# Loads of x and of the weights shared between the queues of SyncE and ScalarE

### What does this kernel compute?

```python
def _gn(v, G=32, eps=1e-05):
    g = v.reshape(B_, H_, W_, G, C_ // G)
    m = jnp.mean(g, axis=(1, 2, 4), keepdims=True)
    s = jnp.var(g, axis=(1, 2, 4), keepdims=True)
    return ((g - m) / jnp.sqrt(s + eps)).reshape(v.shape)

qkv = (x @ w_qkv.T).reshape(B, T, N, 3, H, hd)
...
attn = jnp.einsum('bhnqd,bhnkd->bhnqk', q, k) * scale
attn = jnp.where(causal_mask, -jnp.inf, attn)
attn = jax.nn.softmax(attn, axis=-1)
out = jnp.einsum('bhnqk,bhnkd->bhnqd', attn, v)
out = jnp.transpose(out, (0, 3, 2, 1, 4)).reshape(B, T, N, C)
return out @ w_proj.T + b_proj
...
x = x + _L0_conv_ref(_gn(x), L0_conv_w_qkv, L0_conv_w_proj, L0_conv_b_proj)
```

### What was edited?

The odd pieces of x and the weights q and p are issued by ScalarE on its own queue, ahead of its other work; the even pieces, the weights k and v and the bias stay with SyncE. Semaphores and all that waits for them stay as they are.

```diff
+        def load_piece(eng, i):
+            at = slice(PIECE_AT[i], PIECE_AT[i + 1])
+            eng.dma_start(x_all[:, at], x[:, at]).then_inc(x_loaded[i], 16)
+
+        def load_w(eng, kind):
+            n = KINDS.index(kind)
+            eng.dma_start(w_raw[:, n, :, :], w[:, n, :, :]).then_inc(w_loaded[kind], 16)
+
...
         @block.sync
         def _(sp):
-            for i in range(PIECES):
-                at = slice(PIECE_AT[i], PIECE_AT[i + 1])
-                sp.dma_start(x_all[:, at], x[:, at]).then_inc(x_loaded[i], 16)
-            for kind in "kqvp":
-                n = KINDS.index(kind)
-                sp.dma_start(w_raw[:, n, :, :], w[:, n, :, :]).then_inc(w_loaded[kind], 16)
+            for i in range(0, PIECES, 2):
+                load_piece(sp, i)
+            for kind in "kv":
+                load_w(sp, kind)
             sp.dma_start(b_in[:, :], b_proj).then_inc(b_loaded, 16)
...
+            for i in range(1, PIECES, 2):
+                load_piece(act, i)
+            for kind in "qp":
+                load_w(act, kind)
             act.wait_ge(cleared, 1)
             act.activation(warm[:, :], zero[:, :], ACT.Exp)
```

### What did one profiled run look like?

One profiled execution on the slowest core, in us unless ns is written; L12 is line 12 of the kernel. 1 busy time (PEld: TensorE's weight loads), 2 busy tenths in 40 slices (PEclk: granted clock), 3 DMA queues, 4 the chain that ended last, 5 costly groups with the idle time before them and its releaser, 6 DMA issues.

```text
span 130.0 us, 3863 instructions; the slowest of 8 cores (127.1 to 130.0 us)
## 1 busy us (share of the span) xinstructions
PE 107.6 (83%) x1645; PEld 96.5 (74%) x1645; DVE 75.3 (58%) x166; ACT 52.2 (40%) x96; POOL 58.7 (45%) x59
## 2 busy tenths in 40 slices
PE   0010096999499999999999999999999999999990
PEld 0010042698398898989899999999999999897990
DVE  1086897689503355837465464646367768877242
ACT  4064300597555817435563436664431413121000
POOL 6069920106200297637373737272727364671000
PEclk9999999999959999999999999999999999999999
DMA  3999999900000000000000000000000022004053
GB/s 79 233 291 303 313 320 325 326 20 0 0 0 5 15 0 5 3 5 0 5 5 0 5 0 5 0 8 0 5 0 5 0 92 95 8 0 187 17 230 131
DMA packets 3377, 9.88 MB, mean 76 GB/s; under 512 B 512, under 2 KB 1440, under 8 KB 3360
## 3 DMA queue, kind: packets, MB, share of 16 engines
q1 hardware_dynamic: 3360, 9.64, 23.1%
HBM read 7.18 MB, written 2.41 MB: 74 GB/s over the span
## 4 chain that ended last, share of the span: by engine, by line
PE 69%; DMA 10%; DVE 8%; SPq 5%; ACT 4%; issue 2%; POOL 0%; DVEq 0%; ACTq 0%
PE acc L330 25%; PE acc L325 18%; PE acc L327 14%; DMA x_all<-in_x 10%; PE o_bank L361 7%; PE s_bank L343 6%; SPq L267 5%; ACT w_hi L449 3%; DVE x_lo L546 2%; DVE w_lo L525 1%; DVE raw L533 1%; DVE pT_pair L495 1%; DVE mv L537 1%; ACT k_pair L420 1%; DVE x_all L508 1%
## 5 line engine op out<-in xcount | busy, mean ns | idle before, releaser
L612 POOL TENSOR_TENSOR probs<-probs,peak 128x384 f32<-128x384 f32 (+1 forms) x13 | 10.8, 832 | 29.4 <-DVE peak L478 29.4
L619 POOL TENSOR_TENSOR p_pair<-probs,inv_pair 128x768 f32<-128x768 f32 (+1 forms) x13 | 19.3, 1482 | 8.3 <-DVE inv_pair L487 5.9
L476 DVE TENSOR_TENSOR probs<-s_bank,mask 128x384 f32<-128x384 f32 (+1 forms) x13 | 7.2, 556 | 22.6 <-PE s_bank L343 22.6
L330 PE MATMUL acc<-x_hi,w_hi 128*128 128x384 f32 (+2 forms) x72 | 17.8, 356 | 2.2 <-ACT k_pair L420 1.8
L420 ACT ACTIVATE k_pair<-acc,k_bias,parity 128x384 f32<-128x384 f32 (+1 forms) x24 | 14.8, 675 | 7.2 <-PE acc L330 4.7
L330 PE MATMUL acc<-x_hi,w_lo 128*128 128x384 f32 (+2 forms) x72 | 17.3, 350 | 0.0
L330 PE MATMUL acc<-x_lo,w_hi 128*128 128x384 f32 (+2 forms) x72 | 17.2, 348 | 0.0
L533 DVE BATCH_NORM_STATS2 raw<-x_all 128x6 f32<-128x384 f32 (+5 forms) x22 | 11.9, 595 | 7.2 <-DMA x_all<-in_x 7.2
L330 PEld LDWEIGHTS acc<-x_hi,w_hi 128*128 128x128 f32 x72 | 13.2, 193 | 3.7 <-ACT k_pair L420 2.6
L625 POOL TENSOR_TENSOR x_all<-x_all,v_bias 128x384 f32<-128x384 f32 (+1 forms) x13 | 13.2, 1015 | 3.0 <-ACT x_all L411 3.0
L411 ACT COPY x_all<-acc 128x384 f32<-128x384 f32 (+1 forms) x13 | 6.2, 480 | 20.4 <-PE acc L325 20.4
(11 more groups left out here) (60 smaller groups left out, 176.3 us busy)
## 6 DMA issues: line engine op xcount, KB each, us to landing
w_raw<-in_w SPq DMA_DIRECT2D x4, 576.0 KB, 14.7
x_all<-in_x SPq DMA_DIRECT2D x3, 576.0 KB, 7.3
out<-x_all SPq DMA_DIRECT2D x3, 576.0 KB, 2.8
x_all<-in_x SPq DMA_DIRECT2D x2, 512.0 KB, 11.8
x_all<-in_x SPq DMA_DIRECT2D x1, 624.0 KB, 10.6
out<-x_all SPq DMA_DIRECT2D x3, 208.0 KB, 1.9
x_all<-in_x SPq DMA_DIRECT2D x2, 256.0 KB, 12.2
x_all<-in_x SPq DMA_DIRECT2D x1, 240.0 KB, 12.5
```

Source lines behind the costliest of these rows:

```text
L330: mm = pe.matmul(dst, ws[wi][:, KINDS.index(kind), k, e * P:(e + 1) * P], xs[xi][:, k, last - n:last], **flags)
L612: pool.tensor_tensor(p, p, peak[0:n, t % 2, :].unsqueeze(2).to_broadcast([n, H, T]), ALU.subtract).then_inc(shifted, 1)
L619: pool.tensor_tensor(p_pair[t % 2][0:n], probs[t % 2][0:n].unsqueeze(2).to_broadcast([n, H, PAIR, T]), inv_pair[0:n, t % 2].unsqueeze(3).t ...
```

### What were the times without the change?

| What | Value |
|---|---|
| time, median of 3 runs | 130.91 us (130.83 to 131.32) |
| profiled execution, its own time | 131.79 us |
| span of its slowest core (core 5) | 130.0 us |
| spans of cores 0 to 7 | 129.8, 127.4, 128.4, 127.1, 128.0, 130.0, 127.3, 128.7 us |
| mean granted TensorE clock of cores 0 to 7 | 0.987, 1.000, 0.987, 1.000, 0.987, 0.987, 1.000, 1.000 |
| busy share, core 5 | PE 83%, PEld 74%, DVE 58%, POOL 45%, ACT 40% |
| chain that ended last | PE 69%, DMA 10%, DVE 8%, SP's queue 5%, ACT 4% |

### Did it help?

The kernel now needs 1.1% more time.

| | kernel before | after the change |
|---|---|---|
| time, median of 4 runs | 130.87 us (130.74 to 131.32) | 132.38 us (132.30 to 132.51) |
| ratio | | 1.011, 95% interval 1.0078 to 1.0142 |
| span of the slowest core, one execution of each | 130.0 us | 130.5 us |
| first weight scaled, mean of the cores, same execution | 23.63 us | 24.15 us |
| first weight scaled, latest core, same execution | 24.45 us | 24.64 us |

The kernel became 1.5 us slower. In a second comparison the ratio was 1.0101 (1.0064 to 1.0139). Medians from here on are of undisturbed runs. The profiled executions took 131.79 us before, which is the upper group, and 132.30 us after the change, so the two traces are only 0.5 us apart.

A forecast was written before the change was run, and what follows sets the result against it. The kernel was taken to wait for x until about 24 us; a 1.2 us later end of the statistics passes to the end, giving 132.0 us, range 130.4 to 133.4, with about 1 us either way for TensorE's clock beside it.

The forecast's parts named there:

- a later end of the group norm's statistics: VectorE, before the products: statistics of pieces 4 to 11 end later, 22.7 instead of 21.15 us, taken as 1.2 us.
- TensorE's clock: Core 5, clock 0.51 at 35.3 to 38.5 us: another idle phase removes or adds a stretch, about 1 us either way.
- the second queue brings no bandwidth: Loads of x: the 16 DMA engines are already full with one queue, so only the order of landing changes.
- the pieces of x land in pairs: Loads of x: engines serve both queues in turn; VectorE idles for a pair's first piece, then has two to do.
- the key weights land at about 24 us at the latest: Weight loads: key weights by about 24 us, later ones ahead of use, so only the statistics' delay passes to the end.

The follow-up runs named there:

- the upper group: No edit: the slower runs of the kernel before in the longer comparisons, at 131.4 to 132.1 us; its other group ran at 130.3 to 131.2 us.

### Why was the prediction right in the sign and size, and where its sum was wrong?

- The forecast was 132.0 us with 130.4 to 133.4 as range; 132.38 us was measured. That the two lie so close is in good part luck: the forecast put 1.2 us on a later end of the group norm's statistics, which cost 0.2 to 0.5 us, and nothing in its sum on TensorE's clock, which cost about 1 us.
- The main cause of the loss is TensorE's clock. In its first busy stretch TensorE idles 1.8 us ahead of the last query product, and on some cores its granted clock is then 0.5 (1.2 GHz) for some 3 us. With this gap filled by two matmuls on zeros, the kernel before took 130.81 us and the changed one 131.12 us, side by side. So only 0.3 us (0.5 us by the ratios) of the measured 1.5 us is left. The profiled executions fit: the slowest core has the clock stretch in both, and they are 0.5 us apart, 131.79 and 132.30 us.
- That the second queue brings no bandwidth was right: over 2 to 22 us the mean of the eight cores is 294 GB/s before and after.
- That the pieces of x land in pairs, so that VectorE falls behind with their statistics, was right in kind: on core 0 it works without a wait for data from 17.06 us on. The Trainium skill ("DMA: Bandwidth & Descriptors", section "Queues, rings and completion order") says that each DMA engine takes turns between the queues that it has work for. The first two pieces agree: on core 0 VectorE began the first at 8.29 us instead of 6.12, and the second was there by the time that it had done the first.
- The term that was mis-sized is that delay of 1.2 us. It counted from pieces 4 and 5 both landing at 16.7 us, less 0.3 us for a higher rate. The trace of the kernel before already spoke against this: on core 5 VectorE went from piece 4 to piece 5 at 16.00 us without a wait, so with one queue piece 5 had landed by then, and the same sum from there gives 0.8 us. After the change VectorE began piece 4 on core 0 at 15.79 us and found piece 5 ready behind it, and the statistics ended 0.6 us later than before on that core. Over the cores the first weight was scaled 0.5 us later in the mean, 0.2 us later on the latest core, which sets the time, and 0.2 us earlier on core 5, from which the delay was worked out.
- That the key weights land at about 24 us at the latest, so that nothing else delays, was wrong on core 7: they came at 24.55 us and held ScalarE for 0.2 us after the reciprocal deviation was ready.
- The clock was put beside the sum as about 1 us "either way". It had a side, and a stretch costs more: a core without it needs 104.3 us from its first scaled weight to its end, one with it 105.9. In one execution each, two of eight cores had it before and five after the change; in a second of the changed kernel one core had it, and that run took 131.60 us. What counts is whether a late core has it. In the longer comparisons 22 of 40 runs of the kernel before lie at 131.4 to 132.1 us, where the sum for a core with the stretch puts them; all 13 of the changed kernel lie above the 131.1 us that it gives for the latest core without one.
- A later start does not cost 1.5 us by itself: with one queue and VectorE waiting for pairs, the latest core started 0.2 us later than in the changed kernel, TensorE's gap was 1.55 us instead of 1.83, no core of its trace had the stretch, and it took 130.66 us, 0.6% less than the kernel before beside it.
- Why the change brings the stretch to more cores is shown in part. The statistics now end in one burst, and the matmuls on zeros that they release lie closer to the group sums: from the first of them to the sums it is 5.8 to 6.1 us after the change and 6.4 to 7.2 before, on every core. TensorE idled ahead of the sums for 0.3 to 1.2 us after the change (0.3 to 1.4 in a second trace) and for 0.9 to 2.1 us before. In these three traces 6 of 7 cores that idled 0.33 to 0.64 us there had the late stretch, 2 of 15 that idled 0.68 to 1.56 us, and neither of the two (both before) that idled about 2 us, where the clock fell early, at 22 to 26 us, without cost. That is a relation between cores and not a proof.
- What runs ahead of the gap does decide the loss: with two of the matmuls on zeros left out the idle time was 2.9 to 3.1 us, the early products ran slowly in otherwise idle time, the later gap shrank to at most 1.3 us, and the changed kernel took 130.89 us, as long as the kernel before beside it (130.90). This run shortens the gap itself, so it does not test the shorter idle times.
- Left open: why, of two cores with the same gap of 1.83 us, one gets the stretch and the other doesn't (core 2 after the change idled 0.68 us, then 1.84 us, and stayed at full clock); and why VectorE's low parts of the weights ran without a wait when it had waited for pairs.

### What carries over to other kernels?

Here a second DMA queue on transfers that already filled the DMA engines changed only the order of landing (294 GB/s before and after); read from the trace whom that order starves and what it bunches. Sum the time for each core from one mark that all share (here the first scaled weight) to its end: two clean values, 104.3 and 105.9 us, showed at once that a clock stretch, and not the loads, made most of the difference. And where TensorE has a gap like the one of 1.8 us here in its first busy stretch, try filling it before tuning what leads up to it: the changed kernel took 131.12 us with the gap filled and, in the other comparisons, 132.3 to 132.4 without.

### What did the runs show of the hardware that was not expected?

- Less warming was faster: without two of the matmuls on zeros the changed kernel fell from 132.28 to 130.89 us, as slow products in slack time shortened the gap that came later.
- The granted clock can read 1.00 while matmuls take twice their time: with those two left out, 2.91 us for four records that take 1.54 us elsewhere, and in the kernel before 5.49 us for the eight ahead of the group sums on core 5. Durations have to be read beside it.
- Two queues with equal work did not keep step: with every piece cut in halves, ScalarE's halves took 0.4 to 2.2 us longer from issue to landing than SyncE's from the fourth piece on, over the eight cores.
